# The shared MLP one chunk later, and the token stage and the experts in one block

**Profiler page.** One profiled execution on the slowest core, in us unless ns is written; L12 is line 12 of the kernel. 1 busy time (PEld: TensorE's weight loads), 2 busy tenths in 40 slices (PEclk: granted clock), 3 DMA queues, 4 the chain that ended last, 5 costly groups with the idle time before them and its releaser, 6 DMA issues. The chain is left out here.

```text
span 1158.1 us, 21746 instructions
## 1 busy us (share of the span) xinstructions
PE 1051.1 (91%) x7608; PEld 707.0 (61%) x7608; DVE 678.1 (59%) x1985; ACT 601.8 (52%) x1128; POOL 717.0 (62%) x967
## 2 busy tenths in 40 slices
PE   2799999999999999999999973999956999999994
PEld 0566777677776777677776642566633666556662
DVE  3678787878778787878777642788840222222221
ACT  0667777777767777777767543576611111111110
POOL 3547777786877777786878641156660555665555
PEclk7789999999999999999999995999996999999998
DMA  6211111111102111111111003022111444566522
GB/s 183 57 39 43 35 51 45 34 45 46 46 25 58 38 35 43 51 45 31 48 38 33 20 1 115 4 83 68 49 47 61 94 114 105 109 125 133 130 58 21
DMA packets 73182, 69.71 MB, mean 60 GB/s; under 512 B 29416, under 2 KB 64128, under 8 KB 73082
## 3 DMA queue, kind: packets, MB, share of 16 engines
q1 hardware_dynamic: 40928, 59.73, 18.5%
q0 software_dynamic: 30720, 7.92, 4.9%
q10 hardware_dynamic: 1434, 0.75, 0.2%
HBM read 43.02 MB, written 26.33 MB: 60 GB/s over the span
## 5 line engine op out<-in xcount | busy, mean ns | idle before, releaser
L573 DVE TENSOR_REDUCE score_max<-max_ring 100x1 f32<-100x361 f32 x512 | 267.6, 529 | 133.3 <-PE max_ring L872 127.0
L718 ACT ACTIVATE probs<-scores 120x800 f32<-120x800 f32 (+1 forms) x192 | 160.7, 837 | 61.0 <-PE scores L896 56.9
L421 POOL TENSOR_TENSOR q_block_lo<-minus_max_T,half_rows_bf 64x400 bf16<-64x400 bf16 x128 | 108.6, 849 | 105.2 <-ACT minus_max_T L745 97.8
L872 PE MATMUL max_ring<-k_hi_and_lo,q_block_hi 128*100 128x361 bf16 x512 | 167.2, 331 | 6.2 <-DVE score_max L573 5.7
L1618 POOL DMA_INDIRECT out<-y,output_row x64 | 126.7, 1980 | 25.4 <-issue 25.4
L1702 ACT ACTIVATE expert_silu<-expert_gate_psum 128x500 f32<-128x500 f32 (+1 forms) x48 | 28.1, 585 | 212.9 <-PE expert_up_psum L1656 212.9
L1733 DVE TENSOR_TENSOR expert_hidden<-expert_silu,expert_up_psum 128x500 f32<-128x500 f32 (+1 forms) x48 | 32.4, 674 | 177.4 <-ACT expert_silu L1702 177.4
L892 PE MATMUL scores<-q_block_hi,k_hi_and_lo 128*120 128x400 bf16 (+1 forms) x384 | 133.9, 349 | 0.0
L896 PE MATMUL scores<-q_block_lo,k_hi_and_ones 128*120 128x400 bf16 (+1 forms) x384 | 129.1, 336 | 0.0
L402 POOL TENSOR_TENSOR q_block_hi<-q_hi_twice,pairmask_bf 128x800 bf16<-128x800 bf16 x64 | 95.9, 1520 | 37.0 <-ACT q_hi_twice L703 37.0
L928 PE MATMUL sum_bank<-probs,v 120*32 120x100 f32 (+1 forms) x3072 | 106.5, 256 | 6.2 <-ACT probs L718 6.2
(11 more groups left out here) (196 smaller groups left out, 2014.8 us busy)
## 6 DMA issues: line engine op xcount, KB each, us to landing
ctx_raw<-in_ctx SPq DMA_DIRECT2D x32, 360.0 KB
expert_rows_weighted<-zeros SPq DMA_DIRECT2D x16, 503.9 KB
rows<-expert_rows_weighted SPq DMA_DIRECT2D x16, 503.9 KB
k_hi_and_ones<-k_hi_and_lo SPq DMA_DIRECT2D x64, 90.2 KB, 2.3
expert_gate<-in_w_gate SPq DMA_DIRECT2D x16, 352.0 KB, 5.8
expert_up<-in_w_up SPq DMA_DIRECT2D x16, 352.0 KB, 8.4
expert_down<-in_w_down SPq DMA_DIRECT2D x16, 256.0 KB, 2.9
x<-in_x SPq DMA_DIRECT2D x8, 400.0 KB
```

The costliest lines, as they stand in the source:

```text
L421: nc.gpsimd.tensor_tensor(qbl[b % 3][other, k, 4 * c:4 * c + 4, :], mT[other, :].unsqueeze(1).to_broadcast([64, 4, LQ]), m.half_b[other, : ...
L573: nc.vector.reduce_max(mx[b % 2][:, h ^ 4:(h ^ 4) + 1], mring[h % 2][0:LQ, 0:LK], axis=X).then_inc(max_emptied[h % 2], 1)
L718: nc.scalar.activation(probs[u % 2][0:KN[u % KT], :, :].rearrange("p (c h) q -> p c (h q)", c=2), scores[0:KN[u % KT], :, 0:4 * LQ], ACT.E ...
L872: nc.tensor.matmul(bank, qbh[b % 3][:, k, j, :], keys, start=not clips, stop=True).then_inc(max_filled[h % 2], 1)
```

**Timings so far.**

| | before |
|---|---|
| median of 3 executions | 1150.89 us (1149.52 to 1155.16) |
| the profiled execution's own time | 1159.86 us |
| its span, first to last instruction | 1158.1 us |
| TensorE matmuls busy | 1051.1 us (91%) |
| GpSimd busy | 717.0 us (62%) |
| VectorE busy | 678.1 us (59%) |
| ScalarE busy | 601.8 us (52%) |
| mean granted TensorE clock | 0.955 |

**Task.**

```python
x = x + tanh(g_xattn) * attention(layernorm(x), ctx, ctx)      # ends in O + gelu(O @ Wo.T)
h = layernorm(x)
probs = softmax(h @ router_w + router_b);  vals, idx = top_k(probs, 2);  vals /= vals.sum() + 1e-9
pos = (cumsum(one_hot(idx)) * one_hot(idx)).sum(1) - 1         # place of the row among its expert's
expert_inputs[idx, pos] += h                                   # rows from place 500 on are dropped
expert_outputs = [silu(r @ w_gate[e]) * (r @ w_up[e]) @ w_down[e] for e, r in enumerate(expert_inputs)]
moe = (expert_outputs[idx, pos] * vals).sum(over the 2 choices)
x = x + tanh(g_ffn) * (h + silu(h @ sw_gate) * (h @ sw_up) @ sw_down + moe)
```

**Patch.** The shared MLP of chunk c-2 runs in step c; routing of chunk c-1 and normalisation of chunk c stay where they were. The steps number ten, not nine: the second has no MLP, the ninth has MLP and routing, the tenth the MLP alone. The order on each engine inside a full step is the same. The normalised chunk `h_T` has three buffers. The steps are written out, where six of them were a loop over pairs.

The token stage and the experts become one block: each returns one function per engine, and the block calls them one behind the other. GpSimd no longer waits at the end of the token stage for its scatters; SyncE waits for them ahead of the load of the first expert's rows. The stores of the last two chunks' base go behind the row loads of the first two experts. Both stages share their PSUM banks and the buffers for the hidden rows. SBUF of the context and of attention's weights is given back after attention.

The core of the diff, without changes of indentation:

```diff
-def tokens(nc, ins, m, out):
+def tokens(nc, ctx, ins, m, out):
-    hT = pair("h_T", [128, KH, CN])
+    hT = [sb(f"h_T{s}", [128, KH, CN]) for s in range(3)]
-    hid = pair("shared_hidden", [128, NF, CN])
+    hid = m.hidden
-    gp = [psum(f"gate_psum{s}", [128, 512]) for s in range(2)]
-    up = [psum(f"up_psum{s}", [128, 512]) for s in range(2)]
-    dn = psum("down_psum", [128, 2, D])
-    tp = [psum(f"hT_psum{k}", [128, 512]) for k in range(KH)]
-    pp = psum("positions_psum", [128, 512])
+    gp, up, tp, dn = m.gate_bank, m.up_bank, m.row_bank, m.down_bank[0]
+    pp = m.down_bank[1].rearrange("p j d -> p (j d)")
-    scattered = sem("scattered")
+    scattered = m.rows_scattered
-    down_done, added = sem("down_done"), sem("shared_added")
+    down_done, added = sem("down_done"), m.shared_added
...
-    def over_chunks(eng, step):
-        for c in range(2):
-            step(c, c % 2, True, c > 0)
-        with eng.Fori(1, NC // 2 - 1) as it:
-            for s in range(2):
-                step(it * 2 + s, s, True, True)
-        for c in range(NC - 2, NC + 1):
-            step(c, c % 2, c < NC, True)
+    def over_chunks(step):
+        for c in range(NC + 2):
+            step(c, 0 <= c < NC, 0 <= c - 1 < NC, 0 <= c - 2 < NC)
...
     # SyncE, token stage
-    for c in range(NC):
-        sp.wait_ge(added, 2 * c + 2)
-        sp.dma_start(out[c * CB:(c + 1) * CB, :, :].rearrange("b t d -> t b d"),
-                     m.x[:, c * CB:(c + 1) * CB, :]).then_inc(m.base_stored, 16)
+    for c in range(NC - 2):
+        store_base(sp, m, out, c)
...
     # VectorE, token stage
-        def step(c, s, lead, trail):
-            t = 1 - s
-            if not lead:
-                below_max(c - 1)
-                hidden(c - 1, t, 0)
-                choose(c - 1)
-                hidden(c - 1, t, 1)
-                place(c - 1, t)
-                hidden(c - 1, t, 2)
-                add(c - 2, 1)
-                add(c - 1, 0)
-                return
-            if trail:
-                below_max(c - 1)
-                hidden(c - 1, t, 0)
-            statistics(c, s)
-            if trail:
-                hidden(c - 1, t, 1)
-            normalise(c, s)
-            if trail:
-                hidden(c - 1, t, 2)
-                if after_first(c, 2):
-                    add(c - 2, 1)
-                choose(c - 1)
-            base(c, s)
-            if trail:
-                add(c - 1, 0)
-                place(c - 1, t)
+        def step(c, lead, route, mlp):
+            s = c % 2
+            if route:
+                below_max(c - 1)
+            if mlp:
+                hidden(c - 2, s, 0)
+            if lead:
+                statistics(c, s)
+            elif route:
+                choose(c - 1)
+                place(c - 1, 1 - s)
+            if mlp:
+                hidden(c - 2, s, 1)
+            if lead:
+                normalise(c, s)
+            if mlp:
+                hidden(c - 2, s, 2)
+                if c > 2:
+                    add(c - 3, 1)
+            if lead and route:
+                choose(c - 1)
+            if lead:
+                base(c, s)
+            if mlp:
+                add(c - 2, 0)
+            if lead and route:
+                place(c - 1, 1 - s)
...
     # GpSimd, token stage
-    pool.wait_ge(scattered, 16 * 2 * B)
...
     # TensorE, token stage
-        def step(c, s, lead, trail):
-            t = 1 - s
-            if trail:
-                for f in range(NF):
-                    gate_up(c - 1, t, f)
-                    if not lead and f == 2:
-                        positions(c - 1)
-                if after_first(c, 2):
-                    down(c - 2, s, 1)
-            if lead:
-                transposes(c, s)
-            if trail:
-                down(c - 1, t, 0)
-                if lead:
-                    positions(c - 1)
-            if lead:
-                logits(c, s)
+        def step(c, lead, route, mlp):
+            s = c % 2
+            if mlp:
+                for f in range(NF):
+                    gate_up(c - 2, s, f)
+                    if route and not lead and f == 1:
+                        positions(c - 1)
+                if c > 2:
+                    down(c - 3, 1 - s, 1)
+            if lead:
+                transposes(c, s)
+            if mlp:
+                down(c - 2, s, 0)
+            if lead:
+                if route:
+                    positions(c - 1)
+                logits(c, s)
...
     # ScalarE, token stage
-        def step(c, s, lead, trail):
-            t = 1 - s
-            if trail:
-                if lead:
-                    silu(c - 1, t, 0)
-                act.wait_ge(below_done, c)
-                nc.scalar.activation(ex[:, :, :], below[:, :, :], ACT.Exp).then_inc(exp_done, 1)
-                if not lead:
-                    silu(c - 1, t, 0)
-                silu(c - 1, t, 1)
-                silu(c - 1, t, 2)
+        def step(c, lead, route, mlp):
+            s = c % 2
+            if mlp:
+                silu(c - 2, s, 0)
+            if route:
+                act.wait_ge(below_done, c)
+                nc.scalar.activation(ex[:, :, :], below[:, :, :], ACT.Exp).then_inc(exp_done, 1)
+            if mlp:
+                silu(c - 2, s, 1)
+                silu(c - 2, s, 2)
             if lead:
                 take(c, s)
...
+def store_base(sp, m, out, c):
+    sp.wait_ge(m.shared_added, 2 * c + 2)
+    sp.dma_start(out[c * CB:(c + 1) * CB, :, :].rearrange("b t d -> t b d"),
+                 m.x[:, c * CB:(c + 1) * CB, :]).then_inc(m.base_stored, 16)
...
     # experts, SyncE
         def load(e, s, use):
+            if isinstance(e, int) and e == 0:
+                sp.wait_ge(m.rows_scattered, 16 * 2 * B)
+            if isinstance(e, int) and e == 2:
+                for c in range(NC - 2, NC):
+                    store_base(sp, m, out, c)
...
     # experts, TensorE, down
-                if not (isinstance(e, int) and e == 0):
+                if isinstance(e, int) and e == 0:
+                    pe.wait_ge(m.shared_added, 2 * NC)
+                else:
                     pe.wait_ge(y_done[i], e)
...
     # build
-        tokens(nc, ins, m, out)
-        experts(nc, ins, m, out)
+        of_tokens, of_experts = tokens(nc, ctx, ins, m, out), experts(nc, ctx, ins, m, out)
+        with nc.Block() as block:
+            @block.sync
+            def _(sp):
+                of_tokens[0](sp)
+                of_experts[0](sp)
...
```

More of the change, by code:

```diff
@@ new lines, in sb, with pair, psum, sem @@
+    def sb(name, shape, dt=F32):
+        return ctx.enter_context(nc.sbuf_tensor(name, shape, dt))
+    def pair(name, shape, dt=F32):
+        return [sb(f"{name}{s}", shape, dt) for s in range(2)]
+    def psum(name, shape):
+        return ctx.enter_context(nc.psum_tensor(name, shape, F32))
+    def sem(name):
+        return ctx.enter_context(nc.semaphore(name))
+    st = sb("h_stats", [LQ, CB, 6])
+    carrier = sb("h_carrier", [1, 1])
+    mv = pair("h_mean_var", [LQ, CB, 2])
+    var = pair("h_var_eps", [LQ, CB])
@@ new lines, in tokens @@
+    rs = pair("h_rstd", [LQ, CB])
+    h = pair("h_chunk", [LQ, CB, D])
+    hT = [sb(f"h_T{s}", [128, KH, CN]) for s in range(3)]
+    ge = pair("gelu", [LQ, CB, D])
+    h2 = sb("h2", [LQ, B, D + 2])
+    lg = sb("logits", [LQ, CB, E])
+    top = sb("logit_max", [LQ, CB])
+    below = sb("logits_minus_max", [LQ, CB, E])
+    ex = sb("logits_exp", [LQ, CB, E])
+    total = sb("exp_sum", [LQ, CB])
+    pr = sb("router_probs", [LQ, CB, E])
+    v8 = sb("best_values", [LQ, CB, 8])
+    i8 = sb("best_experts", [LQ, CB, 8], U32)
@@ new lines, in tokens @@
+    idx = sb("experts2", [LQ, 2, CB])
+    oh = sb("one_hot", [LQ, 2, CB, E])
+    chosen = sb("chosen", [LQ, CB, E], BF16)
+    extra = sb("chosen_sum", [LQ, E])
+    run = pair("chosen_before", [LQ, E])
+    run_b = sb("chosen_before_bf", [LQ, E], BF16)
+    at = sb("positions_at", [LQ, 2, CB, E])
+    pos = sb("position", [LQ, 2, CB])
+    within = sb("within", [LQ, 2, CB])
+    slot = sb("slot", [LQ, 2, CB])
+    far = sb("far", [LQ, 2, CB])
+    inverse = sb("exp_sum_inv", [LQ, CB])
+    den, den_eps, den_inv = (sb(f"weight_sum{n}", [LQ, CB]) for n in ("", "_eps", "_inv"))
@@ new lines, in batches, with batch, after_first, on_sync @@
+    def batches(t, c):
+        return t[:, bass.ds(c * CB, CB), 0:D]
+    def batch(t, c, j):
+        return t[:, bass.ds(c * CB + j, 1), 0:D].rearrange("p o d -> p (o d)")
+    def over_chunks(step):
+        for c in range(NC + 2):
+            step(c, 0 <= c < NC, 0 <= c - 1 < NC, 0 <= c - 2 < NC)
+    def after_first(c, n=1):
+        return not (isinstance(c, int) and c < n)
+    def on_sync(sp):
+        load_gate_up(sp, (wg, wu, wd), ins["sw_gate"], ins["sw_up"], w_loaded)
+        load_down(sp, (wg, wu, wd), ins["sw_down"], w_loaded)
+        for e in range(2):
+            load_expert_gate_up(sp, ins, m, e, e)
```

(298 more changed lines are left out.)

618 lines of the change are left out of this document (149 added, 469 removed).

**Estimate beforehand.** Bound taken: the hand-over from token stage to experts, 18.7 us of idle TensorE. Gains of 3 (routing) + 2.5 (blocks) + 4 (clock) = 9.5 us, from 1150.89 us, gave 1141.5 us, range 1135 to 1149, chance 0.80 faster.

**Outcome.** The edit saved 1.0% of the run time.

| | before | after |
|---|---|---|
| median, executions taken together | 1154.6 us (1149.52 to 1156.63) | 1141.59 us (1139.41 to 1143.81) |
| ratio, 95% interval | | 0.9898 (0.9872 to 0.9923) |
| span of the profiled execution | 1158.1 us | 1138.7 us |

The account below looks back on a forecast made before the run.

Parts of the forecast that it names:

- The hand-over: Between last scatter and rows load: end of one block and start of the next, inside 7.1 us, go away, saving 2.5 us.
- The steps: Token stage's chunk steps: repeat every 16.8 us, averaged over seven steps (722.27 to 839.73), TensorE nearly always busy.
- Routing 3 us earlier: Token stage: second step without MLP takes about 13.5 us, so last routing and GpSimd issues come about 3 us earlier.
- the rows land at 873 us: Ahead of first expert: rows land near 873, displaced MLP fills TensorE until about 872, so it waits hardly at all.
- The clock, 4 us: First expert: TensorE keeps 2.4 GHz after a short wait; first gate group (3.67 against 1.84 us), up group and transposes gain 4 us.
- The strongest way to the other side: Six full steps each grow 2.5 us from VectorE's worse-placed waits, giving near 1156 us; chance of slower 0.05.

**Why the prediction was right, and where its terms weren't.**

I predicted 1141.5 us, and 1141.59 us was measured. The mechanism was right: the hand-over from the token stage to the experts was the place, TensorE's idle time and its low clock behind it the price. That the two numbers agree to 0.1 us is luck. My sum was a gain of 9.5 us, from a start of 1150.89 us. The median of before in the larger set is 1154.6 us, from which the same sum would have given 1145.1. The medians lie 13.0 us apart, and the ratio of 0.9898 (0.9872 to 0.9923) makes the gain 11.8 us, with 8.9 to 14.8 inside the interval. The rows of the two profiles give 13.7 us, counted from the token stage's first load to the first gate products of the second expert. A sum too small and a start too low cancelled.

The main cause of the gain is that the block's end no longer stands between the scatters and the experts, and that the loop over chunks is written out; the later MLP, which gives the change its name, comes last. All times of the stage that follow are counted from its first load. One after the other, by the second expert's first gate products: with only the loop written out they come 4.8 us earlier (182.0 against 186.7), with one block as well another 5.4 us (176.6), and with the MLP a chunk later another 3.5 us (173.1). Of the loop's 4.8 about 3 are shown to be its own. The block's part is shown once more by itself: the same kernel with the MLP in its old place, the loop written out and SyncE waiting for the scatters had them at 181.2 us in two blocks and at 176.6 in one.

- **The hand-over, said to cost 2.5 us of the 7.1 between the last scatter and the load.** Mis-sized: in one block the load comes 1.41 us behind the last scatter, so 5.7 us went. I took the rest of the 7.1 us for the scatters' own draining, which no row showed. Most of it is the end of the block, by exclusion GpSimd's: with no wait left in GpSimd the load still came 5.53 us behind the last scatter in two blocks. Where GpSimd's last scatter had ended 11.9 us before the block's last sum (the later MLP in two blocks), the change of blocks took 0.28 us.
- **The steps, taken as 16.8 us both before and after.** Missed: the loop. Its four steps took 16.9 to 17.0 us and the two full ones behind it 16.1 and 16.3, which the trace before had shown (807.35 to 823.46 is 16.11); I averaged over all seven, with the first one (17.2, begun at the low clock). With the loop written out alone the four take 16.1 to 16.3 us, 3.1 us less together, and the kernel took 1146.7 us against 1152.89. By the rows, ScalarE then loads SiLU's table ahead of its wait for TensorE and not behind it, and VectorE no longer waits for the SiLU. Of the 4.8 us, 2.7 are there at the last scatter; the rows load (6.5 us against 7.3) and an earlier return of the clock make up the rest, and neither of those two is tied to the loop: the early return came in no other trace with the loop written out in which TensorE waited there.
- **Routing 3 us earlier, because the second step has no MLP.** It came, and bought nothing. The last scatter ends 3.1 us earlier than in the same kernel with the MLP put back (149.4 against 152.5 us), and the rows are there 3.1 us before TensorE wants them (860.3 against 863.4 in the trace). I had the rows land at 873 us, a microsecond behind the end of the displaced MLP at 872; from the stage's first load that is 164.5 and 163.5 us. Measured were 157.2 for the rows and 160.2 for the MLP. With the shorter hand-over the MLP came last, so the routing's 3 us didn't count. TensorE lost 12.6 us at the start of the stage, where its first MLP group comes at 26.3 us and not at 13.7, and works those off at the end: the first expert's transposes start at 160.2 us with the later MLP and at 160.1 without it.
- **The clock, 4 us.** Right: from the first expert's transposes to the second expert's gate products it takes 12.8 us in the changed kernel, 16.7 in the kernel before, and 16.5 in the changed kernel with the MLP put back. With it put back TensorE was idle for 11.88 us, at a granted clock of 0.50 in the last of them, and the first gate products took 3.67 us; in the changed kernel it worked through, at 1.00, and they took 1.92. This is all that the later MLP gives, and only in one block: in two blocks it delays the block's end, and the kernel took 1150.26 us, against 1146.7 with the MLP in its old place and the loop written out.

The strongest way to the other side, full steps that grow by 2.5 us each because VectorE meets its waits in a worse place, didn't come: five of the six take 16.1 to 16.3 us and the first 17.7, as with the loop written out alone (the first there 17.6). So the later MLP changes nothing inside a step.

By time alone the last 3.5 us stay unsettled: measured side by side the changed kernel was at 0.9883 (0.9864 to 0.9903) of before, and with the MLP put back at 0.9907 (0.9883 to 0.9930); measured apart, the order was the other way, 0.9898 and 0.9888. The two pairs of traces agree, with 3.5 and 3.9 us.

**What to carry to other kernels.**

Work moved from behind a wait to fill it is only moved: ask what the engine does at the place where the work is now missing, and count the gain at the next instruction that both versions must run, not at the wait. Look at the boundary itself, too: a gap between the last DMA's issue and the next stage's first load may belong to the end of the block, and not to the data; a wait placed in the consumer's queue shows the difference. And compare steps inside a loop with those outside it, before averaging over them.

**What the runs showed of the hardware that I had not expected.**

A block in which GpSimd, with no wait of its own, was the last engine at work ended late: the next block's first load was issued 5.53 us behind the last indirect DMA, though in another version SyncE saw the data landed 1.41 us behind it. Which part of GpSimd's end takes this time isn't shown by these rows. A table load of ScalarE (1.28 us) ran ahead of the wait of its activation in written-out code, and behind it in all four steps of a loop; the loop's waits compare with a count worked out from the loop's variable, which may be the reason, but no run tried that alone.
